# Transposed scores of the last six units over six PSUM banks, third chunk's projection and squares in the drained output bank

## The diff under test

From unit 58 on the transposed scores go over banks 5, 0, 1, 2, 3, 4, and TensorE's program is written out: two units of transposed scores, then a whole pair of P times V. The third chunk's (chunk 2's) projection and squares no longer use the ring of three but bank 6, once its P times V output is drained. That drain stands earlier in VectorE's program; the chunk's inverse sum comes one unit earlier on ScalarE, its logarithm and inverse root of the norm after the last exponential instead of after units 61 and 62. On VectorE the drain of the last sequence now comes ahead of that chunk's norm. The MLP's bank pairs become (5, 0), (1, 2), (3, 4), and the first three MLP steps each wait for the exponentials of unit 62, 63 and 64 counted from 1.

```diff
-P_PROJECT_LATE, P_MEAN_LATE, P_LN_LATE = (10, 12, 13)
+P_PROJECT_LATE, P_MEAN_LATE, P_LN_LATE = (10, 12, 15)
+P_INVERSE_SUM_LATE = 7
+WIDE_FROM = UNITS - 6
+WIDE_BANKS = [5, 0, 1, 2, 3, 4]
+MLP_BANKS = [(5, 0), (1, 2), (3, 4)]
 ...
+def key_bank(v):
+    if v < 2 * WIDE_FROM:
+        return RING + v % RING
+    return WIDE_BANKS[(v - 2 * WIDE_FROM) % (2 * RING)]
 ...
             def project(c):
-                projected = ring_bank(item("project", c))
+                if c < EARLY:
+                    projected, done = ring_bank(item("project", c)), s_a
+                else:
+                    projected, done = bank[:, 6, :], s_proj
+                    pe.wait_ge(s_od, B - 1)
 ...
             def mean_square_2(c):
 ...
-                    squares, done = ring_bank(item("square", c)), s_a
+                    squares, done = bank[:, 6, :], s_ss2
+                    pe.wait_ge(s_y_late, 1)
 ...
             def key_scores(u):
 ...
-                if v + 1 >= RING:
+                if u >= WIDE_FROM:
+                    if u == WIDE_FROM:
+                        pe.wait_ge(s_ad, drained(item("scores", UNITS - 1, 1)))
+                    pe.wait_ge(s_e, v - 2 if u < WIDE_FROM + RING else v + 2 - 2 * RING)
+                elif v + 1 >= RING:
                     pe.wait_ge(s_e, v + 1 - RING + 1)
 ...
             def mlp_in(n):
 ...
                 if n == 0:
                     pe.wait_ge(s_w_parts, 6)
-                    pe.wait_ge(s_ad, drained(len(ITEMS) - 1))
-                if n == 1:
-                    pe.wait_ge(s_e, 2 * UNITS)
+                if n < 3:
+                    pe.wait_ge(s_e, 2 * (UNITS - 2 + n))
 ...
-            for p in range(UNITS + LEAD):
+            for p in range(WIDE_FROM + LEAD):
 ...
+            key_scores(UNITS - 6)
+            key_scores(UNITS - 5)
+            for t in range(KT):
+                p_times_v(UNITS // 2 - 4, t)
+            project(NC - 2)
+            key_scores(UNITS - 4)
+            key_scores(UNITS - 3)
+            for t in range(KT):
+                p_times_v(UNITS // 2 - 3, t)
+            key_scores(UNITS - 2)
+            key_scores(UNITS - 1)
+            mean_square_2(NC - 2)
+            for t in range(KT):
+                p_times_v(UNITS // 2 - 2, t)
             mlp_in(0)
-            for u in range(UNITS - LAG, UNITS):
-                p_times_v(u // 2, u % 2)
+            for t in range(KT):
+                p_times_v(UNITS // 2 - 1, t)
 ...
                     if c >= EARLY and behind == P_LN_LATE:
                         ln_norm_2(c)
-                    if c >= EARLY and behind == P_LN_LATE + 1:
                         inverse_norm_2(c)
 ...
-                    if behind == P_INVERSE_SUM:
+                    if behind == (P_INVERSE_SUM if c < EARLY else P_INVERSE_SUM_LATE):
                         inverse_sum(c)
 ...
-                if p == G * (B - 1) + LAG + LEAD:
+                if p == G * (B - 1) + LEAD + 1:
                     drain_output(B - 2)
 ...
             last_reciprocal(0)
+            drain_output(B - 1)
             norm_2(NC - 2)
-            drain_output(B - 1)
```

More of the change, by code:

```diff
@@ L111, in ring_items @@
         items += [("turn", k) for k in range(RING_TURNS) if turn_position(k) == p]
-        items += [("project", c) for c in range(NC - 1) if project_position(c) == p]
-        items += [("square", c) for c in range(EARLY, NC - 1) if square_position(c) == p]
+        items += [("project", c) for c in range(EARLY) if project_position(c) == p]
     return items
@@ L299, in build @@
         s_ss2 = sem("s_ss2")
-        s_y3 = sem("s_y3")
-        s_rs3 = sem("s_rs3")
+        s_y_late = sem("s_y_late")
+        s_rs_late = sem("s_rs_late")
         s_xn2 = sem("s_xn2")
@@ L676, in project @@
                 pe.wait_ge(s_on, c + 1)
-                nc.tensor.matmul(projected, proj_w, o_num[:, c, :], start=True, stop=True).then_inc(s_a, 1)
+                nc.tensor.matmul(projected, proj_w, o_num[:, c, :], start=True, stop=True).then_inc(done, 1)
             def mean_square_2(c):
@@ L717, in key_scores @@
                         rows = slice(r * HEAD_ROWS, (r + 1) * HEAD_ROWS)
-                        mm = nc.tensor.matmul(bank[:, RING + (v + r) % RING, t * N:(t + 1) * N],
+                        mm = nc.tensor.matmul(bank[:, key_bank(v + r), t * N:(t + 1) * N],
                                               k_stack[rows, c % STACKS, g, at + t * 128:at + (t + 1) * 128],
@@ L752, in slot_banks @@
                     if before == "project":
-                        pe.wait_ge(s_y3, 1)
+                        pe.wait_ge(s_y_late, 2)
                     elif before == "square":
-                        pe.wait_ge(s_rs3, 1)
+                        pe.wait_ge(s_rs_late, 2)
                     else:
                         pe.wait_ge(s_gated, before + 1)
-                return [bank[:, 2 * (j % 3) + i, :] for i in range(2)]
+                return [bank[:, i, :] for i in MLP_BANKS[j % 3]]
             def project_last():
@@ L844, in _ @@
                     turn_maxima(p // 4 - 1)
-                for c in range(NC - 1):
+                for c in range(EARLY):
                     if p == project_position(c):
@@ L992, in square_2 @@
             def square_2(c):
-                act.wait_ge(s_y3, 1)
+                act.wait_ge(s_y_late, 2)
                 act.wait_ge(s_squares, c - 2 + 1)
@@ L1003, in ln_norm_2 @@
                     return
-                act.wait_ge(*((s_ad, drained(item("square", c))) if c < NC - 1 else (s_rs3, 1)))
+                act.wait_ge(s_rs_late, c - EARLY + 1)
                 logarithm(rs2[:, c, :], s_inv2)
@@ L1033, in _ @@
                     nc.scalar.activation(p_exp[:, u % 4, par, :, :],
-                                         bank[:, RING + v % RING, :].rearrange("p (t q) -> p t q", t=KT),
+                                         bank[:, key_bank(v), :].rearrange("p (t q) -> p t q", t=KT),
                                          ACT.Exp, scale=D ** -0.5).then_inc(s_e, 1)
@@ L1068, in _ @@
                     act.wait_ge(s_silu, n - 1)
-                nc.scalar.activation(sig_x1[:, n % 2, :], bank[:, 2 * (SLOTS_MLP.index(n) % 3), :], ACT.Sigmoid,
+                nc.scalar.activation(sig_x1[:, n % 2, :], bank[:, MLP_BANKS[SLOTS_MLP.index(n) % 3][0], :], ACT.Sigmoid,
                                      bias=vec[:, V_B1 + m:V_B1 + m + 1]).then_inc(s_sig_x1, 1)
@@ L1284, in _ @@
                         over_sum(c)
-                    if p == project_position(c):
+                    if c < EARLY and p == project_position(c):
                         n = item("project", c)
@@ L1288, in _ @@
                         residual(c, n % RING, s_ad)
+                    if c >= EARLY and p == project_position(c):
+                        dve.wait_ge(s_proj, 1)
+                        residual(c, 6, s_y_late)
                     if c == NC - 2 and p == project_position(c) + 1:
-                        dve.wait_ge(s_ad, drained(item("project", c)))
+                        dve.wait_ge(s_y_late, 1)
                         dve.wait_ge(s_squares, EARLY)
@@ L1293, in _ @@
                     if c >= EARLY and p == square_position(c):
-                        n = item("square", c)
-                        dve.wait_ge(s_a, n + 1)
-                        guard_2(c, n % RING, s_ad)
+                        dve.wait_ge(s_ss2, 1)
+                        guard_2(c, 6, s_rs_late)
                     if c < EARLY and behind == P_NORM:
@@ L1299, in _ @@
             last_reciprocal(0)
+            drain_output(B - 1)
             norm_2(NC - 2)
-            drain_output(B - 1)
             for n in range(NC * MT):
                 c, m = divmod(n, MT)
-                first = 2 * (SLOTS_MLP.index(n) % 3)
+                first, second = MLP_BANKS[SLOTS_MLP.index(n) % 3]
                 dve.wait_ge(s_sig_x1, n + 1)
@@ L1315, in _ @@
                 b1 = vec[:, V_B1 + MT + m:V_B1 + MT + m + 1]
-                nc.vector.scalar_tensor_tensor(out=gated[:, n % GB, :], in0=bank[:, first + 1, :], scalar=b1,
+                nc.vector.scalar_tensor_tensor(out=gated[:, n % GB, :], in0=bank[:, second, :], scalar=b1,
                                                in1=silu[:, n % 2, :], op0=ALU.add, op1=ALU.mult).then_inc(s_gated, 1)
@@ L1323, in _ @@
                 if n == AT_RESIDUAL:
-                    dve.wait_ge(s_proj, 1)
-                    residual(NC - 1, 2 * (SLOTS_MLP.index("project") % 3), s_y3)
+                    dve.wait_ge(s_proj, 2)
+                    residual(NC - 1, MLP_BANKS[SLOTS_MLP.index("project") % 3][0], s_y_late)
                 if n == AT_GUARD:
-                    dve.wait_ge(s_ss2, 1)
-                    guard_2(NC - 1, 2 * (SLOTS_MLP.index("square") % 3), s_rs3)
+                    dve.wait_ge(s_ss2, 2)
+                    guard_2(NC - 1, MLP_BANKS[SLOTS_MLP.index("square") % 3][0], s_rs_late)
                 if n == AT_NORM:
```

## What the kernel has to compute

```python
def _adaln(x, c, ...):          # shift, scale from silu(c)
    norm = jnp.maximum(jnp.linalg.norm(x, axis=-1, keepdims=True) * x.shape[-1] ** (-0.5), EPS)
    return x / norm * norm_w * scale[:, None, :] + shift[:, None, :]

def _attention(x, attention_mask, qkv_w, proj_w, proj_b):
    attn = jnp.einsum('bhnd,bhmd->bhnm', q, k) * HEAD_DIM ** (-0.5)
    attn = jnp.where(mask == 0, -jnp.inf, attn)       # and 0.0 where a whole row is -inf
    out = jnp.einsum('bhnm,bhmd->bhnd', softmax(attn), v).transpose(0, 2, 1, 3).reshape(B, N, C)
    return out @ proj_w.T + proj_b

def _mlp(x, w1, b1, w2, b2):
    x1, x2 = jnp.split(x @ w1.T + b1, 2, axis=-1)
    return jax.nn.silu(x1) * x2 @ w2.T + b2

x = x + _attention(_adaln(x, c, ...), attention_mask, ...)
x = x + _mlp(_adaln(x, c, ...), ...)
```

## Baseline

| what | value |
|---|---|
| median of 3 runs | 170.63 us (169.99 to 171.02) |
| profiled execution, its own time | 170.57 us |
| its span in the profile | 168.8 us |
| TensorE busy | 148.4 us (88%) |
| VectorE busy | 141.1 us (84%) |
| ScalarE busy | 134.1 us (79%) |
| GpSimd busy | 87.0 us (52%) |

### Its profile

One profiled execution on the slowest core, in us unless ns is written; L12 is line 12 of the kernel. 1 busy time (PEld: TensorE's weight loads), 2 busy tenths in 40 slices (PEclk: granted clock), 3 DMA queues, 4 the chain that ended last, 5 costly groups with the idle time before them and its releaser, 6 DMA issues.

```text
span 168.8 us, 3694 instructions
## 1 busy us (share of the span) xinstructions
PE 148.4 (88%) x1312; PEld 75.2 (45%) x1312; DVE 141.1 (84%) x236; ACT 134.1 (79%) x249; POOL 87.0 (52%) x139
## 2 busy tenths in 40 slices
PE   7878777969999999899979899887989999998992
PEld 7654234413444344334323234332226866785870
DVE  8876999886899999988998898984554999959992
ACT  8489866974899899978999969999778764797740
POOL 8439957391557442947365573363000565426660
PEclk9999999975999999999999999999999999999999
DMA  4857551647102374512021030130220300010103
GB/s 94 259 201 218 147 165 39 180 138 212 40 4 70 94 220 110 148 68 64 6 82 46 6 102 26 31 101 4 67 59 0 115 14 2 0 62 0 62 4 124
DMA packets 15336, 14.28 MB, mean 85 GB/s; under 512 B 2718, under 2 KB 14422, under 8 KB 15318
## 3 DMA queue, kind: packets, MB, share of 16 engines
q1 hardware_dynamic: 13910, 13.12, 25.7%
q0 software_dynamic: 1408, 0.93, 2.1%
HBM read 4.34 MB, written 3.15 MB: 44 GB/s over the span
## 4 chain that ended last, share of the span: by engine, by line
PE 39%; DVE 26%; ACT 15%; issue 12%; POOL 6%; DVEq 0%; POOLq 0%; ACTq 0%
DVE neg_max L1182 16%; PE bank L739 12%; ACT p_exp L1033 9%; PE bank L646 7%; POOL gated_lo L549 6%; PE bank L718 5%; PE bank L677 2%; PE bank L789 2%; PE bank L593 1%; DVE k_stack L1092 1%; PE bank L790 1%; PE bank L791 1%; DVE xn L1308 1%; ACT h L897 1%; ACT o_den L882 1%
## 5 line engine op out<-in xcount | busy, mean ns | idle before, releaser
L1182 DVE TENSOR_REDUCE neg_max<-bank 128x2 f32<-128x512 f32 x128 | 81.4, 686 | 8.3 <-PE bank L646 6.6
L1033 ACT ACTIVATE p_exp<-bank 128x512 f32<-128x512 f32 x128 | 69.3, 596 | 11.8 <-PE bank L718 10.5
L739 PE MATMUL bank<-p_exp,v_all 128*25 128x256 f32 x512 | 41.6, 399 | 0.7
L549 POOL TENSOR_TENSOR gated_lo<-rs,gated_hi 128x512 fp32r<-128x512 f32 x14 | 18.4, 1312 | 26.4 <-ACT gated_hi L1062 25.0
L646 PE MATMUL bank<-k_stack,q_stack 62*128 62x256 bf16 x256 | 25.8, 278 | 6.6 <-DVE neg_max L1182 4.3
L718 PE MATMUL bank<-q_stack,k_stack 64*128 64x256 bf16 x256 | 25.6, 276 | 5.3 <-ACT p_exp L1033 5.3
L526 POOL DMA_DIRECT2D q_stack<-max_rows x32 | 17.7, 555 | 18.2 <-ACT max_rows L982 13.5
L646 PEld LDWEIGHTS bank<-k_stack,q_stack 62*128 62x128 bf16 x256 | 8.4, 94 | 31.8 <-DVE neg_max L1182 26.5
L718 PEld LDWEIGHTS bank<-q_stack,k_stack 64*128 64x128 bf16 x256 | 11.4, 97 | 14.0 <-ACT p_exp L1033 8.9
L739 PEld LDWEIGHTS bank<-p_exp,v_all 128*25 128x25 f32 x512 | 9.5, 103 | 16.7 <-issue 8.4
L510 POOL CAST max_parts<-neg_max 128x16 bf16<-128x16 f32 x16 | 3.1, 196 | 21.8 <-DVE neg_max L1182 21.8
(11 more groups left out here) (122 smaller groups left out, 221.0 us busy)
## 6 DMA issues: line engine op xcount, KB each, us to landing
q_stack<-parts SPq DMA_DIRECT2D x18, 128.0 KB
k_stack<-parts SPq DMA_DIRECT2D x18, 128.0 KB
o_rows<-o_sb SPq DMA_DIRECT2D x8, 256.0 KB, 2.1
o_den<-o_rows SPq DMA_DIRECT2D x8, 128.0 KB, 3.2
o_num<-o_rows SPq DMA_DIRECT2D x8, 128.0 KB, 3.0
out_t<-o_num SPq DMA_DIRECT2D x8, 128.0 KB, 1.9
back<-back_w SPq DMA_DIRECT2D x1, 832.0 KB, 8.5
x_sb<-x_t SPq DMA_DIRECT2D x3, 256.0 KB, 5.3
```

What stands on the lines that cost most here:

```text
L549: nc.gpsimd.tensor_tensor(gated_lo[:, n % GB, :], gated[:, n % GB, :], gated_hi[:, n % GB, :].bitcast(F32), ALU.subtract).then_inc(s_gated ...
L739: mm = nc.tensor.matmul(bank[32 * j:32 * j + V_WINDOW, 6 + b % 2, half * N:(half + 1) * N], v_all[:, b, t, :, :].rearrange("p h w -> p (h ...
L1033: nc.scalar.activation(p_exp[:, u % 4, par, :, :], bank[:, RING + v % RING, :].rearrange("p (t q) -> p t q", t=KT), ACT.Exp, scale=D ** -0 ...
L1182: nc.vector.tensor_reduce(out=neg_max[:, k % 2, :, par, g], in_=bank[:, n % RING, :].rearrange("p (t k) -> p t k", t=KT), axis=AX.X, op=AL ...
```

## Forecast, written ahead of the run

ScalarE's exponentials set the pace where the change acts, VectorE behind it. Drain 1.1 to 1.4 us earlier less the 0.88 us norm gains 0.2 to 0.5: 170.63 - 0.4 = 170.2 us, between 169.2 and 171.2.

## Measured

The kernel now needs 0.66% less time.

The changed kernel took 169.59 us, median of 20 runs (167.84 to 170.64); the kernel before took 170.50 us beside it (168.86 to 171.56). The ratio is 0.9934 with a 95% interval of 0.9909 to 0.9958, so it is faster by 0.66%, or 1.1 us of 170.5 by the ratio. Here and in the experiments the ratio is not quite the quotient of the medians, since it leaves out the runs that fell in a slower state of the chip and compares with runs of the kernel before taken beside each kernel (for the experiments their median was 171.05 us). The profiled execution has a span of 167.1 us where that of before had 168.8.

A forecast was written before the change was run, and what follows sets the result against it.

The forecast's parts named there:

- VectorE's first MLP product sets the end: Behind the exponentials VectorE is the limit, busy 17.18 of 17.50 us; only bringing its first MLP operation forward shortens the kernel.
- One of ScalarE's two waits goes, the one behind the squares; the one behind the projection stays in part: ScalarE's idle 1.01 and 0.95 us: squares should cost nothing; projection between units 59 and 60 leaves 0.8 us.
- The sum and its inverse ahead of unit 56 delay the turned maxima by about 0.75 us: On ScalarE, sum and inverse now precede unit 56, delaying that half's turned maxima by about 0.75 us.
- The norm of the third chunk, hidden before, comes onto the path behind the drain and costs 0.88 us: VectorE's norm, 0.88 us and hidden at 126.98 before, now comes behind the last drain and is subtracted from its gain.
- The last drain comes 1.1 to 1.4 us forward: At the kernel's last P times V: it ends, and its drain comes, 1.1 to 1.4 us earlier.
- TensorE's fragmented starts: On TensorE, the fragmented starts are saved too; no separate size given, counted within the 1.1 to 1.4 us.
- The logarithm and the inverse root move at no gain, as ScalarE's sum is equal: The third chunk's two operations move behind the last exponential; both ran before the table load already, so ScalarE's sum stays equal.
- Unit 60 may wait for its maxima until about 121.6 us: Maxima transfer to transposed score taken as 3.7 us; unit 60 may wait until about 121.6 and leave 1.4 us idle.
- ScalarE's part: Of ScalarE's 1.96 us of waits, 0.5 to 1.2 us come back.
- The net gain: Whole kernel: drain 1.1 to 1.4 us earlier, less 0.88 for the norm, gives 0.2 to 0.5 us gained.

## Looking back

### Why the prediction was right, and what it sized too small

The main cause of the measured gain is TensorE's order: with the last six units' transposed scores issued in twos over six banks, TensorE runs without a pause from unit 59 (counted from 0) to the last P times V, and the last drain of P times V starts 1.71 us earlier, counted from the last row maxima (12.72 us instead of 14.43). The same kernel with six banks, but one unit at a time, drains at 14.33 us and took 1.0035 of the time before. The order in twos with only three banks took 1.0116. It needs both parts.

The windows view shows where the 1.71 us come from: the kernel before and the kernel after, from unit 57's transposed scores to the start of the last P times V, and the kernel after from unit 59 on:

```profile
core 0: us, PE busy (x) PEld busy (x) DVE busy (x) ACT busy (x) POOL busy (x), PEclk, DMA share, GB/s
116.31:128.47 12.16, 10.39 (x94) 3.49 (x94) 6.06 (x8) 9.99 (x20) 1.10 (x2) 1.00 0.15 45
116.20:125.99 9.79, 9.39 (x95) 3.93 (x95) 5.08 (x6) 8.73 (x19) 1.10 (x2) 1.00 0.19 54
117.88:125.99 8.11, 8.11 (x79) 3.56 (x79) 4.42 (x6) 7.05 (x15) 0.39 (x1) 1.00 0.23 66
```

The same 94 matmuls (the 95th only starts at the edge) keep TensorE busy 1.00 us less when they run in longer groups, and its idle time falls from 1.77 to 0.40 us. Of these 2.37 us 0.67 are lost ahead of the stretch, which begins 1.80 us after the last maxima instead of 1.13; 1.70 are left. From unit 59 on TensorE is busy for all of the 8.11 us. The profile models where a matmul ends, so the split into busy and idle time is rough; the 2.37 us as a whole are not.

- *VectorE's first MLP product sets the end.* This held. From that product to the end of the span there were 38.59 us before, 38.59 after, 38.60 with the norm put back in front of the drain, 38.63 with one unit at a time and 38.60 with three banks. In these five executions whatever happened ahead of it counted in full, and nothing behind it changed.
- *One of ScalarE's two waits goes, the one behind the squares; the one behind the projection stays in part.* Right: 1.01 and 0.95 us became a single wait of 1.01 us, so 0.95 us came back. The part left was forecast as 0.8 to 1.4 us, what comes back as 0.5 to 1.2.
- *The sum and its inverse ahead of unit 56 delay the turned maxima by about 0.75 us.* Right: their copy to rows starts 2.11 us after the last maxima instead of 1.43, 0.68 us later.
- *The norm of the third chunk, hidden before, comes onto the path behind the drain and costs 0.88 us.* Right: drain and first product came forward by 1.71 and 0.92 us, so the norm costs 0.79. With the norm back ahead of the drain alone, the first product came 0.53 us earlier and the kernel took 0.9913 of the time before; not the whole 0.79, since the sigmoid is then the next limit.
- *The last drain comes 1.1 to 1.4 us forward.* This is the term that was too small; it came 1.71 us forward. The forecast built it from ScalarE's 0.5 to 1.2 us and a rest for TensorE's fragmented starts, which leaves 0.2 to 0.6 us for these; the rows above show 1.00. It took ScalarE as what sets the pace to the end. In the kernel after, the last P times V started 1.22 us after the last exponential had ended (0.55 before), and TensorE had no pause: from unit 59 on it was TensorE that set the pace.
- *The logarithm and the inverse root move at no gain, as ScalarE's sum is equal.* The forecast looked at the table load alone. In the kernel before the logarithm put 0.40 us between two exponentials (124.94 to 125.34), and TensorE's last transposed scores waited 0.37 us for the second of them. With one unit at a time they were moved too and the drain came no earlier, so the move alone brings nothing; whether the new order needs it stays open.
- *Unit 60 may wait for its maxima until about 121.6 us.* Wrong, and it rests on a misread row. The forecast took 3.7 us from the issue of a maxima transfer (111.21) to the transposed score that a row said it had released (114.88), as the time of a landing. It made the forecast of ScalarE's part wide; it is not what made the drain's term small, as ScalarE's part came out within its range.

The net gain was forecast as 0.2 to 0.5 us, 0.4 in the sum; the trace shows 0.92, and the runs 0.66% of 170.5, which is 1.1 us (by the interval 0.7 to 1.6). The time, 169.59 us against 170.2, lay within the range, but that says little of the sizes: the range reached from 0.6 us slower to 1.4 us faster than the kernel before. The highest chance, 0.47, had been given to a change within 0.5%, and 0.35 to a gain above it, which the 0.66% are.

On the misread row: the weight load at 114.88 named the DMA, but the matmul beside it names the exponential. TensorE's timeline of the kernel before, then the stacked operand's tile for the two transfers issued at 111.21 and 111.76 in the kernel before, then for the last two in the kernel after:

```profile
114.91 0.39 PE L718 MATMUL bank<-q_stack,k_stack 64*128 64x256 bf16 x4 [0.27 <-ACT p_exp L1033]
```

```profile
DMA to landing us min/median/max: 2.3/2.4/2.5
```

```profile
DMA to landing us min/median/max: 1.7/1.9/2.1
```

The first two had landed by 111.76 + 2.5 = 114.3 us, ahead of the weight load. In the kernel after, the two transfers ran on GpSimd's queue from 117.17, 0.55 us each, so the second was issued near 117.72 and landed by 117.72 + 2.1 = 119.8. Unit 60's transposed scores started at 120.25, straight behind the projection and without a wait; what held them was the pair of P times V and the projection, from 118.20 on. Over the whole execution of the kernel before, the 32 such transfers took 1.6 to 3.4 us, with a median of 2.0; in the kernel after 1.6 to 3.8. The Trainium skill, in DMA: Bandwidth & Descriptors, section Anatomy of one DMA — SWDGE (gpsimd) path, gives a fixed cost of about 2.0 us for a DMA issued by GpSimd; the median of these 4 KB transfers agrees, single ones differ from it.

### What to carry to other kernels

An engine that works in order hides a long foreign operation only if its consumer already holds enough work; here two units of lead needed the free banks and the order together, and either alone gained nothing. Count too what longer groups of the same work save on the engine itself: here the same matmuls took 1.00 us less. Once the waits of one engine are gone, ask which engine sets the pace next. After moving work behind a wait, look at what stood in the shadow of the old wait: here the moved norm took back 0.79 of 1.71 us. Where a wait has two inputs, a landing time comes from the statistics of just these transfers, not from the row that their consumer names.

### What the runs showed of the hardware

With the transposed scores in twos over three banks, TensorE's clock fell in the profiled execution. The windows view of that kernel, with the granted clock behind GpSimd's busy time, shows the stretch ahead, the slow one and the one behind it:

```profile
core 0: us, PE busy (x) PEld busy (x) DVE busy (x) ACT busy (x) POOL busy (x), PEclk, DMA share, GB/s
...
118.00:120.10 2.10, 1.10 (x16) 0.23 (x8) 1.29 (x2) 2.04 (x5) 1.10 (x2) 1.00 0.01 2
120.10:123.88 3.78, 3.78 (x22) 1.16 (x22) 0.00 (x0) 1.21 (x3) 0.00 (x0) 0.55 0.29 89
123.88:126.00 2.12, 1.37 (x24) 0.54 (x24) 1.44 (x2) 1.65 (x4) 0.00 (x0) 1.00 0.34 91
```

The granted clock was 0.55 on average from 120.10 to 123.88, and 0.50, the lower level of 1.2 GHz, from 120.40 to 123.60; behind it it was full again. A P times V and the projection took 0.84 and 0.82 us longer than in the kernel after. Ahead of it TensorE was busy 1.10 of 2.10 us. That the waits brought the clock down was not tested: it is one execution. The Trainium skill, in TensorE: Matmul & The Clock Gate, section What's actually happening, says that the clock depends on how busy the engine has been and gives it two levels, 1.2 and 2.4 GHz; the 0.50 and the 1.00 read here agree with the levels.
